# Taylor attention with its numerators and denominators in one set of products, divided by token between 32x32 block transposes

## The chip, the cores and the metric

One Trainium2 chip, all eight cores, each running the same program on one sequence of 512 tokens. The metric is device time in microseconds of the slowest core. The page and all rows below are of core 7, the slowest in the profiled execution.

## The reference

One macaron block in f32, for each of 8 sequences of 512 tokens with 128 features:

```python
x = x + 0.5 * ffn(layernorm(x))       # E=8 experts, top 2, 128 -> 512 -> 128, relu
x = x + attn(layernorm(x))
x = x + 0.5 * ffn(layernorm(x))

def attn(x):                          # 8 heads of 16, 512 tokens
    normed = rms_norm(x, gamma)
    q, k, v = heads(normed @ w_q) * 16**-0.5, heads(normed @ w_kv)...
    q, k = [1, q, q (x) q / sqrt(2)], [1, k, k (x) k / sqrt(2)]     # second Taylor expansion
    kv_state, k_sum = einsum('nd,ne->de', k, v), sum_n k
    out = (q @ kv_state) / max(q @ k_sum, 1e-5)
    return out @ w_out
```

## The kernel before

Tokens are worked on in two halves of 256 (`TH`), each of two chunks of 128 (`HC`). Everything is written out by hand, one instruction stream for each engine (`@block.tensor`, `vector`, `scalar`, `gpsimd`, `sync`), joined by semaphores that only count up; each engine works strictly in the order of its stream, so the order of the calls is the schedule.

**FFNs.** Each FFN is a list of 32 units (`UNITS`); a unit is 512 columns of hidden activations: `mm1` (six f32r products into a z bank, three for each 256 columns: high and low parts), `round_h` on ScalarE (relu, rounded part `hh`), `split_h` on VectorE (remainder `hl`), and three units later (`LAG`) `mm2` (six products into a y bank). `ffn(f)` of every engine runs over the units u; what else an engine does at unit u stands in `misc` (TensorE, between mm1 and mm2), `before_split` and `after_split` (VectorE, around `split_h`) and in the ScalarE loop. The z banks are two PSUM banks and `DEN`; `z_bank` gives the rotation (before: only two of them for the first eight units of the second FFN, since `DEN` is then used by attention). The last y bank is `N`.

**Routing.** For each route (all tokens in the first FFN, each half in the second): `logits`, `shift_logits` (3 small VectorE steps), `first_expert` (4), `second_expert` (6), `gate_values` (6), `transpose_gates` on TensorE, `copy_gT` on ScalarE, `gate_rows`, `copy_rows`, and the rows of the other experts by DMA through DRAM. `gate_y` multiplies an expert's output by its gates.

**Attention.** The query's features are squares of linear forms, ten chunks of 128 (`QCH`): `query_forms(g, p)` makes two chunks for half g in z bank p%2, `square(g, p)` on ScalarE writes them to `phq`. `sum_keys` adds the state of the heads transposed in `kvT`, which is transposed again into `kvA_p` (eight heads, 128 features x 32 columns, of which 16 are values and the 17th is the denominator's) and `kvB_p` (the rest of the features, 4 heads in 32-row strips, for two groups of heads). `place_kvA` (ScalarE) and `place_kvB` (VectorE) copy them apart: `numA`, `numB` hold the values, `denA`, `denB` the denominator's column repeated 16 times, so that each denominator comes out on 16 rows beside its 16 numerators. `heads_den(g)` makes the denominators of half g, 128 tokens at a time (`DEN`, then `Q`), `invert_den` floors and inverts them, `heads_out(g)` makes the numerators in `N`, `divide(g)` multiplies, `project(g)` multiplies by `wo` (128x128) and `add_attention(g)` adds to x. In `heads_sums`, eight products of 32 columns each (two per strip, four strips side by side in the array) and two of 64 columns run over the tokens.

**Order around the change.** TensorE: queries(1), heads_den(0), heads_out(0), query_forms(1, 0), project(0), query_forms(1, 1 to 4), transpose_xn(LN2), three fillers (`keep_busy`: products that nobody reads), then the second FFN with logits(1) at unit 0, heads_den(1) at 1, heads_out(1) at 2, transpose_gates(1) at 3, project(1) ahead of unit 5's mm1, gate_rows at 4. VectorE: split_query(1), invert_den twice, divide(0), add_attention(0), LN2's statistics of half 0, centred, scaled, split_xT(LN2), then the second FFN. SyncE: weights are loaded in the order of use; the load of `wo` stands between attention's weights and those of experts 5 to 7.

## Time and profile before

| | us |
|---|---|
| median of 3 runs | 143.56 |
| lowest and highest of them | 143.38, 156.82 |
| profiled execution, its own time | 143.93 |
| span of its slowest core, first to last instruction | 142.2 |
| spans of its eight cores | 140.9 to 142.2 |

| engine | busy us | share of the span |
|---|---|---|
| TensorE products (PE) | 134.3 | 94% |
| TensorE weight loads (PEld) | 115.9 | 82% |
| VectorE (DVE) | 103.1 | 72% |
| ScalarE (ACT) | 71.1 | 50% |
| GpSimd (POOL) | 51.3 | 36% |

Busy time says how full an engine is over the whole span, not which wait ends last at a given place; for that the instructions are read in order of time. Between the profiled execution's own time and its span lie 1.7 us before the first and behind the last instruction. Weight loads overlap products.

### The profile page before, as it was taken

To read this page: it belongs to the slowest core of one execution; us is meant where nothing else is said; L and a number is where in the kernel's file an instruction comes from. 1 tells how busy PE (TensorE), PEld (TensorE's weight loads), DVE (VectorE), ACT (ScalarE), POOL (GpSimd) and SP (SyncE) were. 2 spreads that over 40 slices of the span, in tenths; PEclk is the share of its full clock that TensorE was granted. 3 is DMA by queue.
4 is the path that set the end of the run, shared out by engine and by line. 5 is a ranking of instruction groups with operands and counts; after the bars stand their busy time and mean duration, and the time that the engine had idled before them with its cause. 6 is when DMAs were issued, how large, how long until landed. Compare 5 with 4: busy or idle time off the path is not lost.

```text
span 142.2 us, 2851 instructions; the slowest of 8 cores (140.9 to 142.2 us)
## 1 busy us (share of the span) xinstructions
PE 134.3 (94%) x1017; PEld 115.9 (82%) x1017; DVE 103.1 (72%) x263; ACT 71.1 (50%) x148; POOL 51.3 (36%) x78
## 2 busy tenths in 40 slices
PE   6779989999999999999899989999999999999992
PEld 6668867688889999989766677699899988888991
DVE  3586799788987766974886746989599665656582
ACT  3145774997764754344854273254355444444310
POOL 7376503196799551349520010001222222033030
PEclk9999999999999999999999999999999999999999
DMA  2694889163011111020000000002000154110002
GB/s 72 139 248 91 259 224 294 42 146 106 9 42 35 35 43 55 22 37 0 0 5 0 7 0 0 5 3 56 16 0 7 29 120 116 32 37 9 33 2 74
DMA packets 10168, 8.71 MB, mean 61 GB/s; under 512 B 1482, under 2 KB 8330, under 8 KB 10154
## 3 DMA queue, kind: packets, MB, share of 16 engines
q1 hardware_dynamic: 10010, 8.27, 22.8%
q10 hardware_dynamic: 144, 0.26, 0.5%
q8 instruction: 8, 0.13, 0.4%
q14 instruction: 6, 0.05, 0.1%
HBM read 8.20 MB, written 0.29 MB: 60 GB/s over the span
## 4 chain that ended last, share of the span: by engine, by line
PE 69%; DVE 13%; issue 7%; DMA 3%; POOL 3%; ACT 2%; SPq 1%; POOLq 0%; DVEq 0%
PE z L860 7%; PE z L865 6%; PE y L835 6%; PE z L861 6%; PE y L836 6%; PE y L837 6%; PE N L835 3%; PE N L837 3%; PE N L836 3%; DMA x<-in_x 3%; PE DEN L865 2%; PE DEN L861 2%; PE DEN L860 2%; DVE hl L1244 2%; DVE xn L1307 1%
## 5 line engine op out<-in xcount | busy, mean ns | idle before, releaser
L626 ACT ACTIVATE hh<-z 128x512 fp32r<-128x512 f32 x46 | 27.5, 598 | 31.6 <-PE z L865 31.4
L1244 DVE SCALAR_TENSOR_TENSOR hl<-z,hh 128x512 fp32r<-128x512 f32 x46 | 31.4, 685 | 13.3 <-ACT hh L626 13.0
L558 POOL TENSOR_TENSOR acc<-acc,gy 128x256 f32<-128x256 f32 (+1 forms) x18 | 16.6, 925 | 37.5 <-DVE gy L1268 37.4
L835 PE MATMUL y<-hh,w2h 128*128 128x256 f32 (+1 forms) x72 | 23.1, 321 | 0.0
L860 PE MATMUL z<-xTh,w1h 128*128 128x256 f32 (+1 forms) x76 | 22.6, 315 | 0.1
L836 PE MATMUL y<-hl,w2h 128*128 128x256 f32 (+1 forms) x72 | 22.1, 307 | 0.0
L837 PE MATMUL y<-hh,w2l 128*128 128x256 f32 (+1 forms) x72 | 22.0, 306 | 0.0
L861 PE MATMUL z<-xTh,w1l 128*128 128x256 f32 (+1 forms) x76 | 21.8, 305 | 0.0
L865 PE MATMUL z<-xTl,w1h 128*128 128x256 f32 (+1 forms) x76 | 18.4, 306 | 0.0
L1244 DVE SCALAR_TENSOR_TENSOR hl<-DEN,hh 128x512 fp32r<-128x512 f32 x18 | 12.4, 689 | 8.2 <-ACT hh L626 8.1
L497 POOL TENSOR_TENSOR rstd<-var,mhalf 128x2 f32<-128x2 f32 x6 | 4.2, 706 | 32.8 <-DVE var L1298 26.7
L860 PEld LDWEIGHTS z<-xTh,w1h 128*128 128x128 f32 x76 | 14.3, 188 | 1.8 <-issue 0.9
L626 ACT ACTIVATE hh<-DEN 128x512 fp32r<-128x512 f32 x18 | 10.8, 598 | 9.9 <-PE DEN L865 9.8
L550 POOL TENSOR_TENSOR w2l<-stage,w2h 128x512 fp32r<-128x512 f32 x8 | 10.8, 1366 | 12.3 <-ACT w2h L680 12.3
L861 PEld LDWEIGHTS z<-xTh,w1l 128*128 128x128 f32 x76 | 14.3, 189 | 0.7
L835 PEld LDWEIGHTS y<-hh,w2h 128*128 128x128 f32 x72 | 13.6, 188 | 1.3 <-issue 0.2
L836 PEld LDWEIGHTS y<-hl,w2h 128*128 128x128 f32 x72 | 13.6, 188 | 1.2 <-issue 0.4
L837 PEld LDWEIGHTS y<-hh,w2l 128*128 128x128 f32 x72 | 13.6, 189 | 0.7
L865 PEld LDWEIGHTS z<-xTl,w1h 128*128 128x128 f32 x76 | 12.2, 188 | 0.9 <-DVE xTl L1327 0.2
L835 PE MATMUL N<-hh,w2h 128*128 128x256 f32 (+1 forms) x32 | 10.5, 329 | 0.0
L837 PE MATMUL N<-hh,w2l 128*128 128x256 f32 (+1 forms) x32 | 9.9, 310 | 0.0
L836 PE MATMUL N<-hl,w2h 128*128 128x256 f32 (+1 forms) x32 | 9.9, 309 | 0.0
(267 smaller groups left out, 279.2 us busy)
## 6 DMA issues: line engine op xcount, KB each, us to landing
stage<-in_w SPq DMA_DIRECT2D x15, 256.0 KB, 5.5
gate<-gates_dr SPq DMA_DIRECT2D x14, 128.0 KB, 3.3
gate<-gates_dr SPq DMA_DIRECT2D x6, 256.0 KB, 4.5
stage<-in_w ACTq DMA_DIRECT2D x1, 256.0 KB, 3.9
x<-in_x SPq DMA_DIRECT2D x2, 128.0 KB, 3.9
out<-x SPq DMA_DIRECT2D x2, 128.0 KB, 1.7
phq<-in_wkv SPq DMA_DIRECT2D x1, 128.0 KB, 6.0
phq<-in_wq SPq DMA_DIRECT2D x1, 64.0 KB, 4.7
```

What stands on the lines that cost most here:

```text
L497: pool.tensor_tensor(rstd[:, chunks(o % NH)], var[:, chunks(o % NH)], mhalf[:, :], ALU.pow).then_inc(rstd_ready, 1)
L550: pool.tensor_tensor(part_lo[n][rows], stage[rows, n, :], part_hi[n][rows].bitcast(F32), ALU.subtract).then_inc(w_lo[n], 1)
L558: pool.tensor_tensor(acc[:, tokens(q)], acc[:, tokens(q)], gy[:, q % 2, 0:width(q)], ALU.add).then_inc(acc_done, 1)
L626: act.activation(hh[:, v % RING, :], z_of(v), ACT.Relu).then_inc(h_hi, 1)
L835: pe.matmul(out, a_hi, b_hi, start=start, stop=False)
L836: pe.matmul(out, a_hi, b_lo, start=False, stop=False)
L837: return pe.matmul(out, a_lo, b_hi, start=False, stop=stop)
L860: pe.matmul(out[:, cc * w:(cc + 1) * w], w1h[:, e, col], x_hi, start=(cc == 0), stop=False)
L861: pe.matmul(out[:, cc * w:(cc + 1) * w], w1l[:, e, col], x_hi, start=False, stop=False)
L865: mm = pe.matmul(out[:, cc * w:(cc + 1) * w], w1h[:, e, col], x_lo, start=False, stop=(cc == len(cols) - 1))
L1244: dve.scalar_tensor_tensor(hl[:, v % RING, :], z_of(v), 0.0, hh[:, v % RING, :].bitcast(F32), ALU.max, ALU.subtract).then_inc(h_lo, 1)
L1307: ins = dve.tensor_scalar(out, x[:, t, 0:out.shape[1]], mv[:, t, 0:1], rstd[:, t:t + 1], ALU.subtract, ALU.mult)
```

## The change

- **Sums.** `kvA` and `kvB` hold values and denominator column together, as they come (32 columns to a head: 16 numerators, 1 denominator, 15 zeros). `heads_of(g, k)` multiplies four heads of 32 columns, `rest_of(g, k)` adds the other features with one product of 128 columns, both over 256 tokens, for two head groups k; the sums of a half lie in two banks (`N` and `Q` for half 0, `DEN` and `Q` for half 1), with the denominator on row 16 of each strip of 32.
- **Division by token.** `turn_sums(g, k)` transposes a group's sums in 32x32 blocks on VectorE (`dve.transpose`, PSUM to SBUF, 128x256), so that a token's sums lie along a row; `divide(g)` floors and inverts the denominators (16 a lane), multiplies (256 a lane) and transposes back (128x512).
- **Projection.** onT has 16 used rows in each strip of 32 in two groups, so `wo` is loaded by four DMAs into strips of 32 rows, zeroed first by POOL, and `project(g)` has four products (half 1 into `N`).
- **Order.** On TensorE query_forms(1, 0 to 3) stand ahead of project(0); half 1's sums stand behind query_forms(1, 4), ahead of the second FFN; two more fillers (four instructions) stand behind the sums, ahead of transpose_xn(LN2). On VectorE half 1's turns stand between scaled(LN2) and split_xT(LN2), divide(1) behind split_xT(LN2). In the second FFN project(1) stands ahead of unit 2's mm1, add_attention(1) at unit 1; the router of half 0 moves from units 1 and 2 to 2 and 3, its transpose from 3 to 4, its gate rows from 4 to 5. The z banks are three throughout.

```diff
     u = v - UNITS
-    return u % 2 if u < 8 else (u - 8) % 3
+    return u % 3
...
 PAIRS = (0, FIRST_OF[FFN2], FIRST_OF[FFN2] + 4)
-PAIR_UNITS = (8, 4, 14)
+PAIR_UNITS = (8, 5, 14)
 LATE_GATES = {2: 12}
...
         wkv_h, wkv_l = sb("wkv_h", [P, KVW], F32R), sb("wkv_l", [P, KVW], F32R)
-        wo = sb("wo", [P, D])
+        wo = sb("wo", [P, HG, D])
...
-        numA, denA = (place("stage", HEADS, NP, DH).rearrange("p (h a e) -> p h a e", h=HEADS, a=NP) for _ in range(2))
-        numB, denB = (place("stage", HG, NQ, DH).rearrange("p (k j e) -> p k j e", k=HG, j=NQ) for _ in range(2))
-        den, rden, onT = (place("stage", TH) for _ in range(3))
+        kvA = place("stage", HEADS * QUAD).rearrange("p (h e) -> p h e", h=HEADS)
+        kvB = place("stage", HG, NQ, QUAD).rearrange("p (k j e) -> p k j e", k=HG, j=NQ)
+        turned, divided, onT = (place("stage", HG * TH).rearrange("p (k t) -> p k t", k=HG) for _ in range(3))
+        den, rden = (place("stage", HG * TH // QUAD) for _ in range(2))
...
         kvB_p = Q[:, 0, 0:HG * QUAD].rearrange("p (k e) -> p k e", k=HG)
-        den_c = [DEN[:, 0:P], Q[:, 0, 0:P]]
+        sums = ((N[:, 0:TH], Q[:, 0, :]), (DEN[:, 0:TH], Q[:, 0, :]))
+        N_tok = N[:, 0:TH].rearrange("p (c d) -> p c d", c=HC)
         M_tok = M[:, 0:TH].rearrange("p (c d) -> p c d", c=HC)
...
             sem(n) for n in ("kvT_full", "kvs_ready", "kvA_full", "kvB_full", "kvA_ready", "kvB_ready"))
-        den_full, out_full, den_floored, den_ready, on_ready = (
-            sem(n) for n in ("den_full", "out_full", "den_floored", "den_ready", "on_ready"))
+        sums_full, sums_turned, divide_step, on_ready = (
+            sem(n) for n in ("sums_full", "sums_turned", "divide_step", "on_ready"))
...
             sp.dma_start(wkv[:, :], wkv_d).then_inc(attn_loaded, 16)
-            sp.dma_start(wo[:, :], wo_d).then_inc(wo_loaded, 16)
+            sp.wait_ge(zeroed, 5)
+            for j in range(NQ):
+                sp.dma_start(wo[j * QUAD:j * QUAD + DH, :, :],
+                             wo_d.rearrange("(k j i) d -> j i k d", k=HG, j=NQ)[j]).then_inc(wo_loaded, 16)
             for e in (5, 6, 7):
...
                                ALU.add).then_inc(pick_ready, 1)
+            pool.memset(wo[:, :, :], 0.0).then_inc(zeroed, 1)
...
                         pool.memset(phk[:, :, :, FA + FB_ONE + 1:FF], 0.0).then_inc(attn_cst, 1)
-                        pool.memset(numA, 0.0).then_inc(attn_cst, 1)
-                        pool.memset(denA, 0.0).then_inc(attn_cst, 1)
+                        pool.memset(divided, 0.0).then_inc(attn_cst, 1)
...
-                act.wait_ge(attn_cst, 4)
                 act.wait_ge(kvA_full, 1)
-                for t, src in ((denA, kvA_p[:, :, DH:DH + 1].to_broadcast([P, HEADS, DH])), (numA, kvA_p[:, :, 0:DH])):
-                    own_place = moved(t, 0, [[NP * QUAD, HEADS // NP], [QUAD + DH, NP], [1, DH]])
-                    act.activation(own_place, src.rearrange("p (b a) e -> p b a e", a=NP), ACT.Copy).then_inc(kvA_ready, 1)
+                act.activation(kvA, kvA_p, ACT.Copy).then_inc(kvA_ready, 1)
...
                     else:
-                        if u == 0:
+                        if u == 2:
                             exps(1)
-                        if u == 3:
+                        if u == 4:
                             copy_gT(1)
...
             round_query(1)
-            for p in range(QCH // 2 - 1):
+            for p in range(QCH // 2):
                 square(1, p)
...
             round_xT(LN2)
-            square(1, QCH // 2 - 1)
             ffn(FFN2)
...
                     if q == FIRST_OF[FFN2] + 2:
-                        pe.wait_ge(on_ready, 2)
+                        pe.wait_ge(res_ready, RES_ATTN + 2)
                 for cc in range(T // w):
...
                     if i == 1:
-                        pe.wait_ge(den_floored, TC)
+                        pe.wait_ge(sums_turned, 2 * HG)
                     else:
...
-            def heads_sums(g, out, fromA, fromB, tok):
-
-                pe.wait_ge(q_squared, g * QCH // 2 + HEADS // 2)
-                pe.wait_ge(kvA_ready, 2)
-                for a in range(NP):
-                    for b in range(HEADS // NP):
-                        rows, h = slice(b * QUAD, (b + 1) * QUAD), b * NP + a
-                        pe.matmul(out[rows, :], fromA[:, h, :, :].rearrange("p a e -> p (a e)"), phq[:, h, tok],
-                                  start=(a == 0), stop=False)
+            def heads_of(g, k):
+
+                pe.wait_ge(kvA_ready, 1)
+                pe.wait_ge(q_squared, g * QCH // 2 + (k + 1) * NQ // 2)
+                for j in range(NQ):
+                    pe.matmul(sums[g][k][j * QUAD:(j + 1) * QUAD, :], kvA[:, k * NQ + j, :],
+                                   phq[:, k * NQ + j, half(g)], start=True, stop=False)
+
+            def rest_of(g, k):
+
+                pe.wait_ge(kvB_ready, 1)
                 pe.wait_ge(q_squared, (g + 1) * QCH // 2)
-                pe.wait_ge(kvB_ready, 2)
-                for k in range(HG):
-                    rows = slice(k * NQ * DH, (k + 1) * NQ * DH)
-                    mm = pe.matmul(out[rows, :], fromB[:, k, :, :].rearrange("p j e -> p (j e)"), phq[:, HEADS + k, tok],
-                                   start=False, stop=True)
-                return mm
-
-            def heads_den(g):
-
-                need(pe, den_floored, g * HC)
-                for c in range(HC):
-                    if c == 1:
-
-                        pe.wait_ge(kvB_ready, 2)
-                    tok = slice(g * TH + c * P, g * TH + (c + 1) * P)
-                    heads_sums(g, den_c[c], denA, denB, tok).then_inc(den_full, 1)
-
-            def heads_out(g):
-                pe.wait_ge(kvB_ready, 2)
-                need(pe, on_ready, g)
-                heads_sums(g, N[:, 0:TH], numA, numB, half(g)).then_inc(out_full, 1)
+                pe.matmul(sums[g][k], kvB[:, k, :, :].rearrange("p j e -> p (j e)"), phq[:, HEADS + k, half(g)],
+                          start=False, stop=True).then_inc(sums_full, 1)
...
                 for c in range(HC):
-                    mm = pe.matmul(M_tok[:, c, :], onT[:, c * P:(c + 1) * P], wo[:, :], start=True, stop=True)
+                    for k in range(HG):
+                        mm = pe.matmul((M_tok, N_tok)[g][:, c, :], onT[:, k, c * P:(c + 1) * P], wo[:, k, :],
+                                       start=(k == 0), stop=(k == HG - 1))
                 mm.then_inc(res_full, 1)
...
                         pe.wait_ge(q_squared, QCH)
-                    if f == FFN2 and u == 5:
-                        pe.wait_ge(gT_plain, 2)
+                    if f == FFN2 and u == 2:
+                        pe.wait_ge(sums_turned, HG + 1)
                         project(1)
...
                         logits(1)
-                    if u == 1:
-                        heads_den(1)
-                    if u == 2:
-                        heads_out(1)
-                    if u == 3:
+                    if u == 4:
                         transpose_gates(1)
                     if u == 7:
+                        pe.wait_ge(gT_plain, 2)
                         transpose_xn(LN2 + 1)
...
             queries(1)
-            heads_den(0)
-            heads_out(0)
-            query_forms(1, 0)
-            pe.wait_ge(wo_loaded, 16)
+            for k in range(HG):
+                heads_of(0, k)
+                rest_of(0, k)
+            for p in range(4):
+                query_forms(1, p)
+            pe.wait_ge(wo_loaded, NQ * 16)
             project(0)
-            for p in range(1, QCH // 2):
-                query_forms(1, p)
+            query_forms(1, 4)
+            heads_of(1, 0)
+            heads_of(1, 1)
+            rest_of(1, 0)
+            rest_of(1, 1)
+            keep_busy(2)
             transpose_xn(LN2)
...
                 dve.wait_ge(res_full, r + 1)
-                dve.tensor_tensor(x[:, chunks(g), :], M_tok,
+                dve.tensor_tensor(x[:, chunks(g), :], (M_tok, N_tok)[g],
                                   x[:, chunks(g), :], ALU.add).then_inc(res_ready, 1)
...
                 dve.wait_ge(kvB_full, 1)
-                mask = own[:, :].unsqueeze(1).unsqueeze(3).to_broadcast([P, HG, NQ, DH])
-                for t, src in ((denB, kvB_p[:, :, DH:DH + 1].to_broadcast([P, HG, DH])), (numB, kvB_p[:, :, 0:DH])):
-                    dve.tensor_tensor(t, src.unsqueeze(2).to_broadcast([P, HG, NQ, DH]), mask,
-                                      ALU.mult).then_inc(kvB_ready, 1)
+                mask = own[:, :].unsqueeze(1).unsqueeze(3).to_broadcast([P, HG, NQ, QUAD])
+                dve.tensor_tensor(kvB, kvB_p.unsqueeze(2).to_broadcast([P, HG, NQ, QUAD]), mask,
+                                  ALU.mult).then_inc(kvB_ready, 1)
...
-            def invert_den(t):
-                c = t % HC
-                part = slice(c * P, (c + 1) * P)
-                dve.wait_ge(den_full, t + 1)
-                dve.tensor_scalar(den[:, part], den_c[c], 2 * DEN_EPS, None, ALU.max).then_inc(den_floored, 1)
-                dve.wait_ge(den_floored, t + 1)
-                dve.reciprocal(rden[:, part], den[:, part]).then_inc(den_ready, 1)
+            def turn_sums(g, k):
+
+                dve.wait_ge(sums_full, g * HG + k + 1)
+                dve.transpose(turned[:, k, :], sums[g][k]).then_inc(sums_turned, 1)
             def divide(g):
-                dve.wait_ge(out_full, g + 1)
-                dve.wait_ge(den_ready, (g + 1) * HC)
+                by_block = [t.rearrange("p k t -> p (k t)").rearrange("p (n i) -> p n i", i=QUAD) for t in (turned, divided)]
+                dve.wait_ge(sums_turned, (g + 1) * HG)
+                dve.wait_ge(attn_cst, 3)
+                dve.tensor_scalar(den, by_block[0][:, :, DH], 2 * DEN_EPS, None, ALU.max).then_inc(divide_step, 1)
+                dve.wait_ge(divide_step, 3 * g + 1)
+                dve.reciprocal(rden, den).then_inc(divide_step, 1)
+                dve.wait_ge(divide_step, 3 * g + 2)
+                dve.tensor_tensor(by_block[1][:, :, 0:DH], by_block[0][:, :, 0:DH],
+                                  rden.unsqueeze(2).to_broadcast([P, HG * TH // QUAD, DH]), ALU.mult).then_inc(divide_step, 1)
+                dve.wait_ge(divide_step, 3 * g + 3)
                 need(dve, res_full, RES_ATTN + g)
-                dve.tensor_tensor(onT, N[:, 0:TH], rden, ALU.mult).then_inc(on_ready, 1)
+                dve.transpose(onT.rearrange("p k t -> p (k t)"), divided.rearrange("p k t -> p (k t)")).then_inc(on_ready, 1)
...
                 else:
-                    if u == 1:
+                    if u == 2:
                         shift_logits(1)
                         first_expert(1)
+                    if u == 3:
                         second_expert(1)
-                    if u == 2:
                         gate_values(1)
...
                         gate_values(2)
-                    if u == 4:
-                        divide(1)
-
             def after_split(f, u):
...
                 else:
-                    if u in (1, 2):
-                        invert_den(HC + u - 1)
+                    if u == 1:
+                        add_attention(1)
                     if u == 4:
-                        add_attention(1)
                         statistics(LN2 + 1)
...
             split_query(1)
-            invert_den(0)
-            invert_den(1)
+            for k in range(HG):
+                turn_sums(0, k)
             divide(0)
...
             scaled(LN2)
+            for k in range(HG):
+                turn_sums(1, k)
             split_xT(LN2)
+            divide(1)
             ffn(FFN2)
```

## Rows read from the trace of the kernel before

**Rows 1.** By stage (the table by windows): us, then busy us and instructions of each engine, granted clock, DMA

```profile
80.30:84.70 4.40, 3.90 (x29) 3.38 (x29) 2.07 (x11) 3.08 (x7) 0.69 (x1) 1.00 0.02 6
84.70:91.20 6.50, 6.50 (x85) 4.53 (x83) 4.84 (x21) 2.36 (x5) 0.00 (x0) 1.00 0.01 3
...
112.00:130.00 18.00, 18.00 (x94) 15.18 (x93) 11.03 (x19) 7.52 (x13) 3.52 (x4) 1.00 0.29 66
```

**Rows 2.** TensorE in order of time: start, us, line, out<-in, rows*columns, shape, instructions

```profile
76.11 0.64 PE L1103 MATMUL DEN<-phq,stage 128*32 128x128 f32 x16
76.68 0.44 PE L1109 MATMUL DEN<-phq,stage 128*64 128x128 f32 x4
...
78.00 1.07 PE L1103 MATMUL N<-phq,stage 128*32 128x256 f32 x16
79.00 0.65 PE L1109 MATMUL N<-phq,stage 128*64 128x256 f32 x4
79.58 0.39 PE L1068 MATMUL z<-qh,forms_of 128*128 128x256 f32 x1
...
80.27 0.68 PE L1131 MATMUL M<-wo,stage 128*128 128x128 f32 x4
```

**Rows 3.** VectorE in order of time, 77 to 81 us, idle before it in brackets

```profile
77.50 0.95 DVE L1458 RECIPROCAL stage<-stage 128x128 f32<-128x128 f32 x1
...
79.70 0.42 DVE L1464 TENSOR_TENSOR stage<-N,stage 128x256 f32<-128x256 f32 x1
80.99 0.42 DVE L1424 TENSOR_TENSOR x<-M,x 128x256 f32<-128x256 f32 x1 [0.87 <-PE M L1131]
```

**Rows 4.** ScalarE in order of time, the first square of half 1

```profile
80.36 0.60 ACT L749 ACTIVATE phq<-z 128x512 f32<-128x512 f32 x1 [3.94 <-PE z L1069]
```

**Rows 5.** TensorE in order of time, 83 to 97 us

```profile
83.64 0.52 PE L928 MATMUL M<-ident,xn 128*128 128x128 f32 x2 [0.29 <-DVE xn L1321]
...
84.73 0.36 PE L860 MATMUL z<-xTh,w1h 128*128 128x256 f32 x1
...
85.88 0.37 PE L860 MATMUL z<-xTh,w1h 128*128 128x256 f32 x1
...
92.04 0.40 PE L960 MATMUL M<-ident,gates_hl 128*40 128x128 f32 x2
92.19 0.37 PE L835 MATMUL y<-hh,w2h 128*128 128x256 f32 x1
...
93.78 0.50 PE L1017 MATMUL Q<-gTs,pick 16*128 16x256 f32 x2
...
95.02 0.61 PE L1131 MATMUL M<-wo,stage 128*128 128x128 f32 x4
95.39 0.36 PE L860 MATMUL z<-xTh,w1h 128*128 128x256 f32 x1
...
96.89 0.28 PE L860 MATMUL z<-xTh,w1h 128*128 128x256 f32 x1
```

**Rows 6.** VectorE in order of time, 86 to 92 us

```profile
86.35 0.69 DVE L1244 SCALAR_TENSOR_TENSOR hl<-z,hh 128x512 fp32r<-128x512 f32 x1 [1.31 <-ACT hh L626]
86.96 0.18 DVE L1337 TENSOR_REDUCE lg<-M 128x16 f32<-128x32 f32 x1
...
89.24 0.69 DVE L1244 SCALAR_TENSOR_TENSOR hl<-z,hh 128x512 fp32r<-128x512 f32 x1
...
91.03 0.11 DVE L1374 TENSOR_TENSOR second<-rank,red 128x16 f32<-128x16 f32 x1
```

**Rows 7.** SyncE in order of time, the load of wo

```profile
16.23 0.43 SPq L482 DMA_DIRECT2D wo<-in_wo  x1
```

**Rows 8.** ScalarE in order of time, w2 of expert 5 rounded

```profile
31.35 0.62 ACT L680 ACTIVATE w2h<-stage 128x512 fp32r<-128x512 f32 x1
```

**Rows 9.** GpSimd in order of time, its first split of w2

```profile
11.80 1.27 POOL L550 TENSOR_TENSOR w2l<-stage,w2h 128x512 fp32r<-128x512 f32 x1 [1.85 <-ACT w2h L680]
```

**Rows 10.** TensorE in order of time, the first fillers

```profile
1.12 3.78 PE L1190 MATMUL y<-filler 128*128 128x128 f32 x16 [1.12 <-DVE filler L1574]
```

More of the change, by code:

```diff
@@ L502, in constants @@
                 pool.memset(own[:, :], 1.0).then_inc(zeroed, 1)
-                pool.wait_ge(zeroed, 6)
+                pool.wait_ge(zeroed, 7)
                 pool.affine_select(out=bias4[:, :], in_=bias4[:, :], compare_op=ALU.is_ge, fill=0.0,
@@ L508, in constants @@
                                    base=0, pattern=[[-QUAD, NQ]], channel_multiplier=1).then_inc(zeroed, 1)
-                pool.wait_ge(zeroed, 8)
+                pool.wait_ge(zeroed, 9)
                 pool.affine_select(out=bias4[:, :], in_=bias4[:, :], compare_op=ALU.is_ge, fill=0.0,
@@ L515, in constants @@
                 pool.memset(vp[:, :, :, DH:QUAD], 0.0).then_inc(zeroed, 1)
-                pool.wait_ge(zeroed, 9)
+                pool.wait_ge(zeroed, 10)
                 pool.memset(vp[:, :, :, DH:DH + 1], 1.0).then_inc(attn_cst, 1)
```

1 line of the change is left out of this document (removed).

## Prediction

> **What bounds the kernel now.** I read the page's busy shares first (TensorE leads by far), then the table by stage, then each engine's instructions in order of time from 76 us on. By stage [rows 1] TensorE has no gap in 84.7 to 91.2 us, nor in 112 to 130 us; its loose place near the change is 80.3 to 84.7 us, busy 3.90 of 4.40. So the second FFN (from 84.73 us [rows 5]) is a queue of TensorE work: what is taken out of it shortens the span, unless TensorE then waits for somebody. In front of it lies a chain bound by latency: the sums of half 0, the division, the projection, LN2's statistics, the transpose, the rounding by ScalarE.
>
> **Part 1: the products of the sums.** Before, one half costs TensorE 76.11 to 79.58 = 3.47 us [rows 2]: denominators for 128 tokens twice (0.57 for the eight heads, and the 64-column pair, together 1.89), numerators for 256 tokens (1.00+0.58). The eight head products go four abreast in 32 columns each: 0.57 us for 128 tokens, 1.00 for 256, so 0.43 for each row of four over 256 tokens and 0.14 fixed. I take 0.15 for each change of block form (estimate from these two rows; bounds: none, and 0.15 every time), and 0.43 for a full 128-column product over 256 tokens (project's two over 128 tokens take 0.44 [rows 2]). After: half 0 is four blocks (four heads, rest, four heads, rest), 4 x (0.43+0.15) = 2.32 us. Half 1 is eight heads, then two rests: 1.00+1.01 = 2.0 us.
>
> **Half 0 in time.** Its start hangs on ScalarE's copy of kvA, one instruction now for two; the gain is bounded by one small instruction, and I take 0.06: start at 76.05. The sums of head group 0 lie in PSUM at about 77.3, of group 1 at 78.45 (TensorE's queue is free at 78.37).
>
> VectorE before: floors, two reciprocals of 0.95 us, the product; onT at 80.12 [rows 3]. After: a block transpose of 128x256 out of PSUM, twice. No row shows one. The nearest is the product, 128x256 out of PSUM at 0.42 [rows 3]; I take that as lower bound and as value, since it moves the same elements through the same ports, and twice that as upper bound. Turns end at 77.75 and 78.92. Then the floor on 16 elements a lane (0.21 from start to start, as 86.96 to 89.24 holds thirteen small steps, some overlapping [rows 6]); the reciprocal of 16 elements (0.17 to 0.95, the row of 128 elements [rows 3]; 0.29 by element count); the product of 256 elements 0.44; the turn back of 512 elements 0.69 (the FFN's split of 128x512 [rows 6]; upper bound 1.38). Sum 1.63 us: onT at 80.55.
>
> **What is now queued ahead of the projection.** One pair of query forms stood ahead of project(0); now four do, and TensorE works in order. From a pair's start to its square's start is 0.78 us (79.58 to 80.36), a square takes 0.60 [rows 2, 4], and the pair after next needs the PSUM bank back. Pairs start at 78.37, 79.0, 79.8 (square 0 ends at 79.75) and 80.45 (square 1 ends at 80.4); the fourth is issued by 81.0. So project(0) goes at 81.0: VectorE's division has 0.45 us of slack. It has four products where there were two: its result comes 0.68+0.44 = 1.12 us after its start [rows 2]: 82.12, against 80.95. **The chain of half 0 is 1.17 us longer.** From add_attention(0) at 80.99 to the transpose is 2.65 us [rows 3, 5]; nothing in the diff shortens it: the transpose's input is there at 84.8.
>
> TensorE spends this stretch on the fifth pair (81.9 to 82.5), half 1's sums (82.5 to 84.5) and two new fillers (four instructions at 0.11, as project's of the same form [rows 2]: 0.44), and reaches the transpose at 84.95. So the moved sums are just covered and the fillers pass on 0.15; half a microsecond more of products would show in full. From the transpose to FFN2's first product is 1.09 us [rows 5]: **FFN2 begins at 86.05, 1.32 us later than before.** VectorE turns half 1 at 84.75 and 85.1, done at 85.5; split_xT behind it is due at 85.95 (ScalarE's rounding must come first): hidden, 0.45 us to spare.
>
> **Part 2: what FFN2 loses and where it then waits.** Out of it go 3.47 us of sums (same instructions as half 0's [rows 2]); project(1) grows from 0.37 (95.02 to 95.39 [rows 5]) to 0.88, by 0.51; the start is 1.32 later: 3.47 - 0.51 - 1.32 = **1.64 us gained, if TensorE never waits**.
>
> It waits at transpose_gates(1), moved from unit 3 to 4. VectorE in its own order: divide(1) behind split_xT, 86.35 to 88.0 (1.63); split_h(0) to 88.6 (0.61 from start to start [rows 6]). split_h(1) waits for ScalarE: unit 1's products start 1.15 behind unit 0's, at 87.2, and the split 1.62 behind them, as 84.73 to 86.35 [rows 5, 6]: 88.8 to 89.4. add_attention(1) to 89.9. The routing's thirteen steps 2.28 (86.96 to 89.24) and, between them, split_h(2) 0.61: 92.8. gate_values up to TensorE's transpose 1.01 (91.03 to 92.04 [rows 5, 6]): **the gates' transpose starts at 93.8; before, at 92.04.** TensorE's own way there: products of units 0 to 3 and the logits 92.04-84.73-3.47 = 3.84, project(1) about 0.98, and mm2(0) with mm1(4) 1.59 (92.19 to 93.78 [rows 5]): 86.05+6.41 = 92.45. So about 1.35 us of wait.
>
> From the gates' transpose, unit 6's products began 4.85 us later (92.04 to 96.89). Already done when the gates come are now mm2(0) with mm1(4), 1.59, and project(1), 0.37. So unit 6 begins at 93.8 + 4.85 - 1.96 = 96.7 against 96.89: **0.2 us earlier**. Behind it nothing in the order differs but the third z bank, and TensorE is full [rows 1]: the 0.2 us reach the end.
>
> **Edits costed at nothing.** Three more issues for wo, 0.43 us each [rows 7], make six weight loads 1.3 us later; the first of them is rounded at 31.35 us [rows 8], some 15 us behind its issue; uncovered it would be up to 1.3. Their wait for POOL's memset: POOL is idle from 9.95 to 11.80 [rows 9] and sets wo there; SyncE comes by at 16.23. POOL's two memsets of 256 elements become one of 512, in its idle time. kvB is one VectorE instruction of 256 for two of 128. gate_y of the first block goes from unit 5 to 6: its y bank is wanted again at unit 9, some three units later. exps(1) moves behind hh(2); VectorE wants it only at unit 3.
>
> **Sum and base.** 142.2 us of span is the profiled execution, 143.93 by its own time; the median of the runs is 143.56. With -0.2 on it: 143.36, said as 143.3.
>
> **The Trainium skill on the price of the turn.** Plain instructions here cost 1.3 to 1.6 ns an element [rows 3, 6]. The Trainium skill, "VectorE: DVE Perf Modes", The three transpose paths, gives 311 ns for VectorE on 128x128 in bf16, in 32x32 blocks only; scaled by elements (an estimate) that is 0.62 for 256 and 1.24 for 512, which by rival B's formula makes 143.7 where the rows make 143.3. No row here bears it out or speaks against it.
>
> **Rivals.**
> A, *the gates come in time*: the fixed 0.15 at a change of form is absent, or VectorE's steps are shorter, so the 1.35 us of wait shrinks. For: 0.15 was read from narrower forms. Against: VectorE's stretch from divide(1) to the gates is mostly measured rows. At the wait's end: 1.64 us, 141.9.
> B, *block transposes cost more than plain instructions* (the other side). With a us more for 256 elements and 2a for 512, half 0 passes on 3a-0.6 (the slack and the fillers' 0.15), half 1's turns 2a-0.45, its turn back 2a, all onto the gates. At twice the plain price (a = 0.42): 0.66+0.39+0.84 = 1.9, so 143.3+1.9 = 145.2. Above before from about a = 0.1, a 256-element turn of 0.52 us. For: an unseen instruction. Against: the plain forms agree closely with each other.
> C, *the wait slows TensorE*: the longest wait in this trace is 1.12 us, at the start, and the 16 filler instructions behind it take 0.24 each, where project's of the same 128x128 form take 0.11 [rows 2, 10]: it can run at half pace. In the stretches of rows 1 the granted clock is 1.00 (2.4 GHz). If the 2.9 us up to unit 6 ran at half, +2.9: 146.1. The Trainium skill, "TensorE: Matmul & The Clock Gate", Part 1, says that an idle array falls back to 1.2 GHz; by that rule too it would be 146.1. The trace shows no such fall in the middle of the kernel.
>
> **Chances.** Forecast (142.7 to 143.9) 0.52; A 0.25; B 0.14; C 0.04; anything else 0.05. Eight in ten: 141.5 (A with both its causes) to 144.8 (B at three quarters). A measurement of this kernel can tell about 2% (2.9 us) from no change: below 140.7 only if A and more hold, 0.05; above 146.4, 0.03; within, 0.92.
>
> **What would show it.** Right: half 0's sums in 2.3 us, turns of 0.42 and 0.69, project(0) 0.4 us behind onT, FFN2's first product near 86, a wait of 1 to 2 us at the gates' transpose, released by VectorE. Wrong: turns above 0.52; transpose_xn(LN2) held back by more than the fillers; no wait at the gates; a clock below 1.00 behind it; TensorE or ScalarE waiting for weights before 45 us.

## The result, and the profile after

| | before | after |
|---|---|---|
| median of 22 runs | 143.47 us | 144.81 us |
| lowest and highest | 143.03, 156.82 | 143.38, 145.71 |
| profiled execution, its own time | 143.93 | 144.81 |
| span of its slowest core | 142.2 (core 7) | 143.1 (core 5) |

The changed kernel takes 1.0065 of the time before, 95% interval 1.0044 to 1.0086: slower by 0.65%, where 0.2 us faster was forecast. All ratios, and all medians of spans below, leave out executions in a slower state, such as the one of 156.82 us. The eight spans after are 141.1, 142.3, 142.1, 142.9, 140.7, 143.1, 140.9 and 140.9 us. Four of the cores are at or under 141.1, as fast as the cores of before, and four up to 2.0 us above that. So the question is in two parts: what the change did on every core, and what makes some cores late.

**The place of the change.** TensorE in order of time, core 5 of after (start, us, line, out<-in, rows*columns, shape, instructions, idle before it in brackets):

```profile
74.20 0.38 PE L1088 MATMUL DEN<-ident,stage 128*128 128x128 f32 x2
...
75.42 0.64 PE L1101 MATMUL N<-phq,stage 128*32 128x256 f32 x8
75.98 0.70 PE L1108 MATMUL N<-phq,stage 128*128 128x256 f32 x2
76.61 0.64 PE L1101 MATMUL Q<-phq,stage 128*32 128x256 f32 x8
77.18 0.70 PE L1108 MATMUL Q<-phq,stage 128*128 128x256 f32 x2
77.53 0.47 PE L1068 MATMUL z<-qh,forms_of 128*128 128x256 f32 x1
...
80.22 1.13 PE L1115 MATMUL M<-wo,stage 128*128 128x128 f32 x8
...
81.75 0.64 PE L1101 MATMUL DEN<-phq,stage 128*32 128x256 f32 x8
...
83.72 0.61 PE L1172 MATMUL y<-filler 128*128 128x128 f32 x4
84.16 0.38 PE L928 MATMUL M<-ident,xn 128*128 128x128 f32 x2
...
85.11 0.36 PE L860 MATMUL z<-xTh,w1h 128*128 128x256 f32 x1
...
92.89 0.40 PE L960 MATMUL M<-ident,gates_hl 128*40 128x128 f32 x2 [1.78 <-DVE gates_hl L1373]
...
95.88 0.28 PE L860 MATMUL z<-xTh,w1h 128*128 128x256 f32 x1
```

The same view of before, the last unchanged step ahead of the sums:

```profile
74.74 0.38 PE L1088 MATMUL DEN<-ident,stage 128*128 128x128 f32 x2
```

This execution was 0.54 us ahead already here, so 0.54 is added to its times for a comparison with before. Half 0's sums take 75.42 to 77.53 = 2.11 us, where [rows 2] show 3.47. FFN2's first product comes at 85.65 on before's scale (84.73 in [rows 5]). The gates' transpose follows at 93.43, after 1.78 us of waiting for VectorE; unit 6's first product at 96.42 (96.89 in [rows 5]): 0.47 us won.

VectorE in order of time, the same core:

```profile
76.72 0.45 DVE L1442 STREAM_TRANSPOSE stage<-N 128x256 f32<-128x256 f32 x1 [0.39 <-PE N L1108]
77.92 0.45 DVE L1442 STREAM_TRANSPOSE stage<-Q 128x256 f32<-128x256 f32 x1 [0.75 <-PE Q L1108]
78.40 0.17 DVE L1448 TENSOR_SCALAR stage<-stage 128x16 f32<-128x16 f32 x1
78.61 0.25 DVE L1450 RECIPROCAL stage<-stage 128x16 f32<-128x16 f32 x1
78.90 0.42 DVE L1452 TENSOR_TENSOR stage<-stage 128x256 f32<-128x256 f32 x1
79.36 0.71 DVE L1456 STREAM_TRANSPOSE stage<-stage 128x512 f32<-128x512 f32 x1
```

The block transposes take 0.45 and 0.71 us, about what the plain instructions of [rows 3, 6] take for as many elements (0.42, 0.69). The Trainium skill's figure, scaled by elements in the prediction to 0.62 and 1.24 (an estimate), is not met in this f32 form; the measurement decides.

**The end.** SyncE is the engine that issues the store of the output and waits for it. That wait, by the groups of waits (us in total, times, longest), of cores 5 and 7 of after:

```profile
SPq L186 <- DMA out<-x: 3.4, 1, 3.4
```

```profile
SPq L186 <- DMA out<-x: 1.4, 1, 1.4
```

It is 3.1, 3.2 and 3.4 us on cores 1, 3 and 5 and 1.4 or 1.5 on the other five; in before (core 7) it is 1.4. Core 2 of after, 142.1 us long, is late without a late store; where, is told below. The DMA queues in the 4 us around that store, core 5 of after (the first two lines are 40 slices of 0.1 us, from 138.5; the rows under them give packets, MB and share of 16 engines):

```profile
DMA  0000000499933699520000000000000000000000
GB/s 0 0 0 0 0 0 0 143 430 348 318 113 103 246 338 338 174 72 0 0 0 0 0 0 0 0 10 10 10 10 10 10 10 21 31 20 20 0 0 0
...
q1 hardware_dynamic: 288, 0.26, 19.8%
q8 instruction: 1, 0.02, 2.7%
```

And of core 7 of before, 3 us from 139:

```profile
DMA  0000000000000000016999733789973100000000
GB/s 0 0 0 0 0 0 0 0 0 0 0 0 0 0 0 0 0 68 246 328 369 355 232 96 109 246 287 396 355 246 110 55 0 0 0 0 0 0 0 0
...
q1 hardware_dynamic: 288, 0.26, 25.6%
```

Nearly all of the store is through after a microsecond, as before. Then, after 0.8 us with nothing, a thin trickle of 10 to 31 GB/s follows, to about 142.2 us. In the same window lies one packet of another queue: 16 KB of instructions, 2.7% of 16 engines for 4 us, that is 1.7 us of one engine. The fetches of code against the first packet of the store, read from the packets of the raw trace, in us:

```
                 core 0    1     2     3     4     5     6     7
last code fetch   -1.5   +0.2  +3.0  +0.2  +3.7  +0.2  -25.2 +3.7
store's last      1.0    2.7   1.0   2.8   1.0   3.0   1.0   1.1
```

Where the fetch starts 0.2 us into the store, the store's last packet comes 1.6 to 1.9 us later than on the others. In before the last fetch is some 12 us ahead of the store on all cores. What can have moved the fetch here is the count of instructions (first lines of both pages of the profile, before then after; busy us, share, instructions):

```profile
PE 134.3 (94%) x1017; PEld 115.9 (82%) x1017; DVE 103.1 (72%) x263; ACT 71.1 (50%) x148; POOL 51.3 (36%) x78
```

```profile
PE 132.1 (92%) x949; PEld 115.6 (81%) x949; DVE 102.4 (72%) x264; ACT 71.1 (50%) x147; POOL 51.5 (36%) x78
```

TensorE has 68 products and 68 weight loads fewer by these lines, and four event instructions fewer by the raw trace (83 for 87): about 140. If code is fetched in blocks of so many instructions, the fetches now fall on other places of the kernel, the last of them on the store. Why the same code comes 1.5 us ahead of the store on one core and 3.7 behind its start on another, no run shows.

The Trainium skill, "Runtime: NRT & Kernel Launch", Instruction fetch mechanics, says that code is refilled in 16 KiB blocks of 256 instructions by the sequencer's own DMA queue. The trace agrees with the size, one packet of 0.02 MB (16 KB in the raw trace). The same section of the Trainium skill calls the cost of such a crossing "mostly hidden"; the store of cores 1, 3 and 5 is where it was not. In the raw trace the trickle is 18 of the store's 288 packets, a sixteenth, on each of the three late cores. They come one after another, and the first starts when the code packet is through (core 5: 1.92 us into the store, the code packet from 0.18 to 1.93). So it looks like the share of one of the 16 DMA engines, the one that carried the code; which engine a packet was on the trace does not say. The Trainium skill, "DMA: Bandwidth & Descriptors", Queues, rings and completion order, has each DMA engine take turns between its queues packet by packet, a whole packet at a time. The trace agrees: the 18 packets wait until the code's is through.

**The stretch between.** A core can also be late before the changed place. So take the time from the unchanged step that both traces show above (L1088, at 74.74 us in before and 74.20 in after) to the issue of the output store, before (core 7) and then after (core 5):

```profile
139.51 0.86 SPq L457 DMA_DIRECT2D out<-x  x2
```

```profile
138.42 0.86 SPq L458 DMA_DIRECT2D out<-x  x2
```

That is 64.8 and 64.2 us. On all eight cores it is 64.7 to 64.8 in before and 64.2 to 64.3 in after: **0.5 us gained everywhere**, as at unit 6. The spread between the cores lies in front of it, where the step comes at 73.4 to 74.7 us in before and at 73.6 to 75.2 in after, and behind it, in the store. Core 2 of after is the one at 75.2. Part of that dates from its start: its TensorE has waited 0.9 us for the first layer norm, as that of core 7 of before has (0.8):

```profile
PE M L928 <- DVE xn L1295: 0.9, 1, 0.9
```

**The theory** after these two traces: the change does locally what was forecast, and gains 0.5 us on every core where 0.2 was forecast, most of what it saves being given back in the wait at the gates; the loss is the last code fetch on the store. Rivals: the loss is in the wait at the gates or the clock behind it; or in wo's four loads, which changed every later transfer.

### The profile page after: what moved, and what is told of

It reads as the page before. It is cut to its first block, busy times and chain, and to the rows that moved or that the text cites. A ratio compares the mean times of both kernels' runs of the same rounds, so it can differ in the third digit from the quotient of the medians.

```text
span 143.1 us, 2715 instructions; the slowest of 8 cores (140.7 to 143.1 us)
## 1 busy us (share of the span) xinstructions
PE 132.1 (92%) x949; PEld 115.6 (81%) x949; DVE 102.4 (72%) x264; ACT 71.1 (50%) x147; POOL 51.5 (36%) x78
## 4 chain that ended last, share of the span: by engine, by line
PE 66%; DVE 15%; issue 7%; ACT 3%; POOL 3%; DMA 3%; POOLq 0%; DVEq 0%
PE y L835 6%; PE z L860 5%; PE y L836 5%; PE y L837 5%; PE z L865 5%; PE z L861 5%; PE N L835 3%; PE N L836 3%; PE N L837 3%; PE DEN L865 3%; PE DEN L860 3%; DMA x<-in_x 3%; PE DEN L861 2%; DVE hl L1232 2%; DVE xn L1295 1%
## 5 line engine op out<-in xcount | busy, mean ns | idle before, releaser
L630 ACT ACTIVATE hh<-z 128x512 fp32r<-128x512 f32 x44 | 26.3, 597 | 27.9 <-PE z L865 27.7
L1232 DVE SCALAR_TENSOR_TENSOR hl<-z,hh 128x512 fp32r<-128x512 f32 x44 | 30.0, 686 | 11.5 <-ACT hh L630 11.3
L860 PE MATMUL z<-xTh,w1h 128*128 128x256 f32 (+1 forms) x72 | 21.2, 312 | 0.0
L861 PE MATMUL z<-xTh,w1l 128*128 128x256 f32 (+1 forms) x72 | 20.8, 306 | 0.0
L1232 DVE SCALAR_TENSOR_TENSOR hl<-DEN,hh 128x512 fp32r<-128x512 f32 x20 | 13.8, 690 | 9.7 <-ACT hh L630 9.5
L630 ACT ACTIVATE hh<-DEN 128x512 fp32r<-128x512 f32 x20 | 11.9, 597 | 12.3 <-PE DEN L865 12.2
L865 PE MATMUL z<-xTl,w1h 128*128 128x256 f32 (+1 forms) x72 | 17.5, 306 | 0.0
L860 PEld LDWEIGHTS z<-xTh,w1h 128*128 128x128 f32 x72 | 13.6, 188 | 0.9
L861 PEld LDWEIGHTS z<-xTh,w1l 128*128 128x128 f32 x72 | 13.6, 189 | 0.7
L865 PEld LDWEIGHTS z<-xTl,w1h 128*128 128x128 f32 x72 | 11.6, 188 | 0.7
```

The lines of the kernel that those rows point to most:

```text
L630: act.activation(hh[:, v % RING, :], z_of(v), ACT.Relu).then_inc(h_hi, 1)
L860: pe.matmul(out[:, cc * w:(cc + 1) * w], w1h[:, e, col], x_hi, start=(cc == 0), stop=False)
L861: pe.matmul(out[:, cc * w:(cc + 1) * w], w1l[:, e, col], x_hi, start=False, stop=False)
L865: mm = pe.matmul(out[:, cc * w:(cc + 1) * w], w1h[:, e, col], x_lo, start=False, stop=(cc == len(cols) - 1))
L1232: dve.scalar_tensor_tensor(hl[:, v % RING, :], z_of(v), 0.0, hh[:, v % RING, :].bitcast(F32), ALU.max, ALU.subtract).then_inc(h_lo, 1)
```

## The experiments

The spans of all eight cores are known for every timed run. "Median core" is the median of all spans of a kernel, "slowest core" the median over executions of the slowest. A core that is late now and then moves only the second, and the time goes by it. Ratios are to the kernel before on the same chip. There were three chips: e1 to e4 (before 144.37 us, median core 141.3, slowest 142.6), e5 to e8 (143.96, 141.2, 142.2), e9 to e11 (143.48, 141.1, 141.75). "The stretch" is the one above, from the step at L1088 to the issue of the store, on the cores of the profiled execution.

**e1, e2: the kernel before, and shifted.** e1 is the kernel before. e2 adds, ahead of each of 29 units of FFN1,

```diff
+                        if f == FFN1 and u < 29:
+                            for _ in range(8):
+                                pe.wait_ge(filler_ready, 1)
```

Two such waits share an instruction: 116 more (203 event instructions in the raw trace, for 87).

> The kernel before, unchanged, for the spans of all cores in many executions. Theory 1 (the loss of the changed kernel sits at the output's store: a fetch of TensorE's code, 16 KB on one DMA engine, now falls on it): here the last fetch comes some 10 us before the store, so nearly no core ends over 1.2 us above the median core, against 27 of 176 in the changed kernel. Rival 2 (such late stores come with any kernel): about as many here.

> The kernel before with 116 instructions more on TensorE's sequencer (two waits each, on a semaphore that is long up), eight waits ahead of each of the first 29 units: same arithmetic, same DMAs, same order. Theory 1: 256 instructions are a block of 16 KB; 116 more move the next fetch from behind the end to about the output's store; some 15% of the cores end 1.5 to 2.5 us late, the slowest core and the time rise by 1 us or more over the median core, beside what the waits cost on all cores (0 to 2 us). Rival (wo's three added DMAs cause the late stores): none here.

e1: ratio 0.9998 (0.9963 to 1.0033); the store's wait 1.4 or 1.5 us on every core, though cores 4 and 0 spanned 142.6 and 143.1. Their stretch is 64.7 to 64.8 us as on the rest, but it begins at 75.2 and 75.7 us, on the others at 73.5 to 74.0: they are late from the start (VectorE waits for the loads of x, on core 4 3.3 us in two waits where core 1 waits 1.9 in one). The expectation missed here: 11 of 88 cores of the timed runs end over 1.2 us above the median core, not nearly none; in e2 it is 14. Over 1.5 us above it are 3 in e1 and 11 in e2. e2: **1.006 (1.0021 to 1.0099)**, median core 141.3 as before, slowest core 143.0. Its store's wait is 3.1 and 3.2 us on cores 4 and 2, and 1.4 on the rest. The DMA queues of core 2, 4.4 us from 138.5, and the store (KB of each of two, us to landing):

```profile
DMA  0000000000002998249991000000000000000000
...
q1 hardware_dynamic: 288, 0.26, 18.2%
q8 instruction: 1, 0.02, 1.4%
...
out<-x SPq DMA_DIRECT2D x2, 128.0 KB, 2.8
```

A kernel without any part of the change shows the same late store, once its code is fetched there (0.2 us into the store on core 4 and 0.8 on core 2, by the raw trace). So wo's loads aren't needed for a late store.

**e3: the changed kernel without the five fillers around LN2's transpose.**

```diff
-            keep_busy(2)
             transpose_xn(LN2)
-            keep_busy(3)
```

> The changed kernel without the five fillers around transpose_xn(LN2): 20 instructions fewer on TensorE's sequencer, output unchanged. Theory 1: the last fetch of code moves by about 1 to 2 us toward the end and mostly behind the store; late cores become rare and the time falls by about 1.2 us, to about 143.3. Rival (wo's DMAs, or the wait at the gates): late cores stay at 15%, and the time falls by no more than the fillers' 0.15 us.

0.9971 (0.9935 to 1.0008), median core 140.7, slowest 142.2. No code is fetched in the last 20 us of any profiled core, and the store's wait is 1.4 or 1.5 us on all. But the slowest core is 1.5 above the median, and 10 of 88 cores are over 1.2 us above it, so "late cores become rare" missed: those that are left are late without a fetch, as core 2 of the profile (stretch 64.2, but it begins at 75.4). The time fell less than forecast, to 143.9. This run took work out as well (though the stretch is 64.2 to 64.3 us, as in the changed kernel), so it doesn't say alone which of the two gained.

**e5, e10: the changed kernel again, and with its count alone changed.** e10 adds ahead of each of 24 units of FFN1

```diff
+                        if f == FFN1 and u < 24:
+                            for _ in range(4):
+                                pe.wait_ge(filler_ready, 1)
```

96 waits, two to an instruction: 48 instructions, as in e4 (the text below calls them 96).

> The changed kernel unchanged, beside the three that follow, on their chip. Theory 1 (everything up to the last addition is some 0.4 us faster, and the loss sits at the store): median core about 0.4 us under the kernel before, one core in seven or so held up by 1.5 to 2.5 us at its store, slowest core and time about as before or up to 1 us over it.

> The changed kernel with 96 instructions more on TensorE, all in the first FFN: four waits that are met at once ahead of each of its first 24 units, none at the gates. The count is that of e4, and no work is added or removed. If the changed kernel is slower because TensorE's last code fetch falls on the output store: the fetch starts about 4 us ahead of the store on every core, as in e4, the store's rows show 1.7 to 1.9 us on all cores instead of 2.7 to 2.9 on some, the slowest core comes 0.6 to 0.9 us earlier than in e5, at a median core unchanged at 141.0 us or some tenths above it, and the ratio is 0.996 to 1.001. The rival (the loss is in the wait at the gates or in the start of the kernel, and e3 gained by the fillers that it left out): 1.004 to 1.007 as in e5. If the 96 instructions themselves cost time, the median core shows it: above 141.3 us.

e5: 1.0045 (1.0011 to 1.0079), median core 141.0, slowest core 142.9; the profile has one late store, on core 6 (3.0 us), with its fetch 0.5 us into it. e10: **0.9995 (0.9968 to 1.0022)**, median core 140.9, slowest core 141.7. The code comes 4.7 to 4.9 us ahead of the store on all eight cores. Core 5, the queues in 131 to 136 us, then its wait for the store:

```profile
DMA  0222100000000000000000060000000000000000
...
q1 hardware_dynamic: 42, 0.03, 2.0%
q8 instruction: 1, 0.02, 1.5%
```

```profile
SPq L186 <- DMA out<-x: 1.4, 1, 1.4
```

The eight spans of e10's profiled execution are 140.6 to 141.0 us, those of the changed kernel 140.7 to 143.1. Nothing in the work differs, and the stretch is the same (64.2 to 64.3 us); idle instructions were added. The interval of e10 lies below that of the first result (1.0044 to 1.0086), though it overlaps that of e5, and the chips differ: against before on its own chip the slowest core is 0.65 us later in e5 and 0.05 earlier in e10. This is what the change is worth without the collision: 0.2 us on the median core of the timed runs, 0.5 on the stretch and, within the interval, nothing by time.

**e4: the same count, half of it at the gates.** 48 of the waits stand in FFN1, 48 in front of transpose_gates(1):

```diff
                     if u == 4:
+                        for _ in range(48):
+                            pe.wait_ge(filler_ready, 1)
                         transpose_gates(1)
```

> The changed kernel with 48 instructions more on TensorE's sequencer: two waits ahead of each of 24 units of the first FFN, and 48 waits (24 instructions) ahead of the gates' transpose, where TensorE waits 1.8 us anyway. Theory 1: the last fetch comes some 3 us earlier, ahead of the store: late cores rare, time about 143.5 plus what the waits in the first FFN cost (0 to 1 us on every core). Rival (wo's DMAs): late cores stay at 15%.

A miss: 1.0165 (1.0113 to 1.0218). The stores were on time, but the granted clock fell on six of the eight profiled cores. Core 3, the longest waits of TensorE, and the table by windows (us, busy us and instructions of each engine, granted clock, DMA share, GB/s):

```profile
PE M L960 <- DVE gates_hl L1378: 1.9, 1, 1.9
PE y L1177 <- DVE filler L1567: 1.1, 1, 1.1
```

```profile
93.00:94.00 1.00, 0.84 (x8) 0.86 (x9) 1.00 (x3) 0.40 (x2) 0.00 (x0) 1.00 0.00 0
94.00:95.00 1.00, 1.00 (x8) 1.00 (x7) 0.92 (x7) 0.35 (x1) 0.00 (x0) 0.60 0.00 0
95.00:96.00 1.00, 1.00 (x5) 0.68 (x3) 0.09 (x1) 0.48 (x1) 0.69 (x1) 0.50 0.10 25
...
99.00:100.00 1.00, 1.00 (x7) 1.00 (x6) 0.28 (x1) 0.60 (x1) 0.00 (x0) 0.50 0.59 76
100.00:105.00 5.00, 4.87 (x35) 4.51 (x35) 2.55 (x6) 1.47 (x3) 0.73 (x1) 0.90 0.04 10
```

After an empty microsecond and more, TensorE works from 93 on; from 94.2 or so the granted clock is 0.50 (1.2 GHz), till past 100 us. The two cores that kept their clock spanned 140.8 and 140.9 us, the six others 143.3 to 144.3. By the stretch, which leaves a late start out, the two took 64.3 and 64.4 us, core 0, at 0.50 for 3.4 us, took 65.8, and the five that stood at 0.50 for 6.8 us took 67.3 or 67.4: the fall costs 1.5 or 3.0 us. This is the prediction's rival C, behind a wait of 1.86 to 1.88 us; the changed kernel, with 1.77 to 1.79 on its eight cores, kept 1.00 there. The waits added in e4 may themselves be part of it; that wasn't tried.

**e6: the gates' transpose one unit later.**

```diff
-PAIR_UNITS = (8, 5, 14)
+PAIR_UNITS = (8, 6, 14)
...
-                        if u == 4:
+                        if u == 5:
                             copy_gT(1)
...
-                    if u == 4:
+                    if u == 5:
                         transpose_gates(1)
```

> The changed kernel with the gates' transpose one unit later (unit 5, ScalarE's copy too, gate rows at unit 6); number of TensorE instructions as in the changed kernel. If the 1.8 us wait of TensorE at the gates is what eats the gain of the moved sums: 1.4 us less wait (one mm1 and one mm2 go ahead), median core 1.2 to 1.4 us below the changed kernel's. Rival (VectorE is behind anyway and TensorE waits for split_h next): under 0.4 us. The late stores stay, since the last fetch of code keeps its place in the code.

0.9969 (0.9931 to 1.0008); median core 139.7 us, 1.3 below e5 on the same chip. TensorE's wait there is

```profile
PE M L960 <- DVE gates_hl L1373: 0.3, 1, 0.3
```

on core 4, and 0.4 on core 5. The stretch is 63.0 to 63.1 us on all cores, 1.2 below that of the changed kernel: so much of what the change wins had been held back by the wait of 1.78 us. The late stores, expected to stay, were not there in the profile: on five cores the code comes 2.9 to 3.7 us behind the store's start and on three 23 to 24 us ahead of it, and the wait is 1.4 or 1.5 us on all. The slowest core, 141.45, is still 1.75 above the median; core 5 of the profile is late from its start (the stretch begins at 76.0 us).

**e7, e11: both at once, on two chips.** The edits of e3 and e6 together. Of the five fillers left out, two are the change's own; three stand in before too.

> Both mends: gates' transpose at unit 5 and no fillers around transpose_xn(LN2). Theory 1: median core 1.4 us below the changed kernel's and no fetch at the store: time 1.5 to 2 us under the kernel before (ratio 0.986 to 0.990). Rival (late stores come from elsewhere): the time falls by no more than e6's.

> The kernel of e7 once more on this chip: the gates' transposes and the copy of the gates' sums one unit later, and the five added fillers left out. If its 0.9 per cent were not an accident of one chip: ratio 0.988 to 0.994, the median core at 139.4 to 139.8 us, no code fetch near the store. If it was: 0.995 or above.

0.9906 (0.9874 to 0.9938), then 0.9896 (0.9856 to 0.9936); median core 139.55 and 139.4, stretch 62.9 to 63.0 on both. e7 stays just short of the 0.986 to 0.990 that was expected. No code is fetched near the store. This is the fastest version, 1.0% under the kernel before.

**e8, e9: the new form in the old order.** e8 keeps the new products, division and projection, but makes half 1's sums at units 1 and 2, turns them at 2, transposes the gates at 3, divides at 4 and projects at 5; the z banks and the three fillers are those of before. Its core:

```diff
-            for p in range(4):
-                query_forms(1, p)
+            query_forms(1, 0)
             pe.wait_ge(wo_loaded, NQ * 16)
             project(0)
-            query_forms(1, 4)
-            heads_of(1, 0)
-            heads_of(1, 1)
-            rest_of(1, 0)
-            rest_of(1, 1)
-            keep_busy(2)
+            for p in range(1, QCH // 2):
+                query_forms(1, p)
```

e9 is e8 with four pairs of forms ahead of project(0) again.

> One part alone: the new form of the sums, the division between block transposes and the four-product projection, in the old order (half 1's sums at units 1 and 2 of the second FFN, router of half 0 at units 1 and 2, projection of half 1 at unit 5, two z banks, no added fillers). Two times 1.3 us of products fall away, project grows twice by 0.44, half 0's division ends 0.5 us later; no wait of 1.8 us at the gates. Theory: median core 0.5 to 1.0 us below before, so the moved order added nothing over the form. Rival (the order is what gains): median core within 0.2 us of before.

> The kernel of e8 (new form of sums, division and projection, half 1's sums at units 1 and 2 as before), with one difference: four pairs of query forms stand ahead of project(0) instead of one, so that TensorE has 1.6 us more of work while VectorE divides. Nothing is added or left out, and the count of instructions is the same. In e8 project(0) waited 1.9 us for the division, and on three of eight cores the granted clock then stood at 0.5 from 80 to 83 us. If that wait and what it does to the clock are what e8 lost: the wait is under 0.4 us, the clock stays at 1.00 through 80 to 85 us on all cores, and the median core spans 140.8 to 141.5 us against 142.8 in e8, with a ratio between 0.995 and 1.003. Rival: the form itself costs (half 1's division at unit 4 is late for project(1) and for the gates): the clock is whole and the median core is still at 142 us or above, ratio about 1.01.

Both missed. e8: 1.0124 (1.0074 to 1.0173), median core 142.8. e9: **1.026 (1.0215 to 1.0306)**, median core 143.0. The longest wait of TensorE, e8 then e9 (core 0 of each):

```profile
PE M L1116 <- DVE stage L1457: 1.9, 1, 1.9
```

```profile
PE M L929 <- DVE xn L1310: 2.2, 1, 2.2
```

In e8 TensorE waits 1.9 us for the division; with forms put in there, the wait isn't gone but stands at LN2's transpose, for VectorE again. The chain from half 0's sums to LN2 is one of latency, and has a hole of about 2 us that TensorE must fill with something. The changed kernel fills it with half 1's sums. The clock, in e8's core 0 and core 1, from 80 to 85 us, then in e9's core 6, from 84 to 92:

```profile
80.00:85.00 5.00, 4.95 (x25) 4.36 (x25) 1.99 (x10) 2.05 (x4) 0.69 (x1) 0.69 0.00 0
```

```profile
80.00:85.00 5.00, 4.49 (x35) 3.98 (x34) 2.42 (x11) 2.94 (x6) 0.69 (x1) 1.00 0.00 0
```

```profile
84.00:86.00 2.00, 2.00 (x16) 1.94 (x16) 0.42 (x1) 0.96 (x2) 0.00 (x0) 0.88 0.00 0
86.00:88.00 2.00, 2.00 (x11) 1.93 (x10) 1.14 (x5) 0.60 (x2) 0.00 (x0) 0.50 0.03 8
...
90.00:92.00 2.00, 2.00 (x12) 1.89 (x9) 1.16 (x7) 0.29 (x1) 0.00 (x0) 0.50 0.00 0
```

The clock fell on three of eight profiled cores of e8 and on five of e9. Cores that kept it spanned 141.7 to 142.8 us in e8 (five) and 141.6 to 142.8 in e9 (three). Their stretch is 65.6 and 65.5 us, against 64.7 to 64.8 of before and 64.2 to 64.3 of the changed kernel: without the move of half 1's sums the form costs even an undisturbed core some 0.8 us over before and 1.3 over the changed kernel. What remains open is why some cores fall and others don't at one and the same wait.

## Why the prediction was wrong, and where it was right

**The step that failed** is the last of part 2: behind unit 6 "nothing in the order differs but the third z bank", TensorE is full, and "the 0.2 us reach the end". They did on the median core (141.0 and 140.9 us against 141.2 and 141.1 on the same chips), with luck in the size, since the stretch up to the store shrank by 0.5. But the time goes by the slowest core, and on some cores an end that the sum took as unchanged, the store, grew by 1.6 to 1.9 us. Among the edits costed at nothing, the count of TensorE's instructions was missing. e2 shows the mechanism without the change, e10 the change without the mechanism. From 143.3 to the 144.81 us measured are 1.5 us. The collision is worth 0.5 to 0.7% by the ratios (1.0045 and 1.0065 against 0.9995), 0.7 to 1.0 us. The rest is not attributed: cores that start late, in any of these kernels, move the slowest core too.

**Half 0's sums**: 2.32 forecast, 2.11 measured; so by the prediction's own 0.43 a change of block form costs 0.10, not 0.15: (2.11 - 4 x 0.43)/4, an estimate.

**Turns, division, turn back**: forecast 0.42, 1.63 in all, 0.69 for the last; measured 0.45, 78.40 to 80.07 = 1.67, 0.71. Rival B, turns at twice the plain price, is out. The floor's 0.21 came out (78.40 to 78.61), though not from the row it was read from: thirteen steps in 2.28 us are 0.18 each.

**project(0)** was to be held by the four pairs of forms to 81.0. It came at 80.76 on before's scale, 0.15 behind the turn back, not 0.45: VectorE had that much less slack.

**FFN2's start**: 86.05 forecast, 85.65 measured, from that and the shorter sums. Half 1's sums took 81.75 to 83.72 = 1.97 (2.0).

**The gates**: transpose forecast at 93.8, measured at 93.43; the wait 1.35 forecast, 1.78 measured. VectorE's sum held within 0.4; TensorE simply was there at 91.65, 0.8 earlier than its 92.45, of which 0.1 is the prediction's own: it took project(1) at 0.98 here and at 0.88 before. So the 0.8 went into 0.4 more of waiting and 0.4 of an earlier gates' transpose. Unit 6 came 0.47 us earlier instead of 0.2.

**Rival A** (the gates in time, 1.64 us): not the case here, but e6 made it so by one unit, and won 1.2 us over the changed kernel, 1.7 over before by the stretch. **Rival C** was told as the least likely, since the trace showed no fall in the middle of the kernel; the changed kernel stands 0.1 us of waiting from where e4 shows it, and three experiments fell into it. Its price, +2.9 us (which on 143.3 makes 146.2, not 146.1), was met where the fall lasted 6.8 us in e4 (3.0); the shorter fall cost 1.5.

## What to carry to other kernels

When an edit changes how many instructions an engine has, look where its code is fetched, and above all whether a fetch now meets the last store; some idle instructions (e10) or fewer fillers (e3) move it away. Look at the spans of all cores, not at the median alone: one late core in eight sets the time. And measure between two steps that the change leaves alone, apart from both ends: here that tells 0.5 us where the spans spread by 2. A wait that a change creates should be taken out by moving the waiting step on (e6), since at 1.9 us and above it cost some cores the clock as well (e4, e8, e9), which can be more than the wait itself.

## What the runs showed of the hardware

- One 16 KB code packet that starts 0.2 to 0.8 us into a 256 KB store makes its last packet 1.6 to 1.9 us later (after, e2, e5); one that starts 1.0 to 1.5 us ahead of it, 0.3 us at most, and one 2.9 us or more behind (after, e2, e5, e6), nothing. What comes late is a sixteenth of the store's packets, 18 of 288.
- Idle waits on TensorE are free where it is busy: 116 instructions more in e2, median core 141.3 us with and without them, stretch 64.7 to 64.8 on all 16 profiled cores of e1 and e2.
- After waits of 1.9, 1.9 and 2.2 us the granted clock fell to 0.50 for some 3 to 7 us, on six, three and five of eight cores (e4, e8, e9); after 1.77 to 1.81 us on none of the 32 profiled cores of after, e3, e5 and e10.
- A block transpose on VectorE in f32 takes 0.45 us for 128x256 out of PSUM and 0.71 for 128x512 from SBUF (after); a reciprocal of 16 elements a lane 0.25, against 0.95 for 128 in [rows 3].
